# An RWKV layer and an attention layer in one kernel: value loads with 16 copies outermost, later weights moved, and the tail of the time mix in halves

## The edit

The 16 copies of a value row become the outermost dimension of the load, and 8 heads the next. So the key channels are put in the order (copy, head) on the partitions, by permuted weights, vectors and selection matrices, and the first state is laid out to fit. At the start Wg, head_sum, Wo and head_out are loaded later. In the last batch the splitting of the channel mix's first weights on ScalarE moves behind the turned copies of its first input. In the tail of the time mix the scale, the gate, the output's copy and its store go in halves, there are fewer warming products, and VectorE and ScalarE make the shifted and mixed first key input of the channel mix there; its tiles move into space that both phases share. In the attentions the next weights use four stages instead of two, and are split one step earlier.

```diff
             def load_s0(n, par):
                 sp.wait_ge(s0_used.sem, s0_used.all(n - 2))
                 sp.sem_inc(passed.sem, 1)
-                sp.dma_start(s0[par][:, :, :], first_state[n, :, :].rearrange("(c p) s -> p c s", p=P))\
+                sp.dma_start(s0[par][:, :, :], first_state[n, :, :, :])\
                   .then_inc(s0_loaded.sem, 16)
...
                 sp.dma_start(unit[u % RING][:, :, :].rearrange("p s l -> p (s l)"),
-                             src.unsqueeze(1).broadcast_to([HT, S, UW * L])).then_inc(unit_loaded[u % RING].sem, 16)
+                             src.unsqueeze(0).broadcast_to([S, HT, UW * L])).then_inc(unit_loaded[u % RING].sem, 16)
...
-                for tile, name in [(w_proj["g"], "Wg"), (pick, "pick"), (head_sum, "head_sum"), (w_proj["o"], "Wo"),
-                                   (head_out, "head_out")]:
-                    sp.dma_start(tile[:, :, :], weights[name]).then_inc(weights_in.sem, 16)
+                sp.dma_start(pick[:, :, :], weights["pick"]).then_inc(pick_in.sem, 16)
...
+                    if c == 0:
+                        sp.dma_start(w_proj["g"][:, :, :], weights["Wg"]).then_inc(pick_in.sem, 16)
+                    if c == CT - 1:
+                        for tile, name in [(head_sum, "head_sum"), (w_proj["o"], "Wo"), (head_out, "head_out")]:
+                            sp.dma_start(tile[:, :, :], weights[name]).then_inc(weights_in.sem, 16)
...
+            def next_mix():
+
+                xc = bridge.kT
+                dve.wait_ge(next_in.sem, 32)
+                dve.wait_ge(ln.out_done.sem, ln.out_done.all(B))
+                dve.tensor_tensor(bridge.shift[:, :, :], xc[:, :, 0:L], xc[:, :, 1:L + 1], ALU.subtract)\
+                   .then_inc(next_shift_done.sem, 1)
+                dve.wait_ge(next_shift_done.sem, 1)
+                for c in range(CT):
+                    r = dve.scalar_tensor_tensor(bridge.xk[:, c, :], bridge.shift[:, c, :], bridge.vecs[:, 2, c:c + 1],
+                                                 xc[:, c, 1:L + 1], ALU.mult, ALU.add)
+                r.then_inc(next_xk_done.sem, 1)
+                dve.wait_ge(next_xk_hi_done.sem, 1)
+                dve.tensor_tensor(bridge.xk_parts[1], bridge.xk[:, :, :], bridge.xk_parts[0], ALU.subtract)
...
-                gate(n, n % 2)
+                for i in range(2):
+                    dve.wait_ge(last_scaled.sem, i + 1)
+                    tiles = slice(2 * i, 2 * i + 2)
+                    dve.tensor_tensor(yg[:, tiles, :], y_sb[:, tiles, :], gT[n % 2][:, tiles, :], ALU.mult)\
+                       .then_inc((yg_done if i else last_gated).sem, 1)
+                next_mix()
...
-                if not next_batch:
-                    next_weights((0, 1))
...
-                if not next_batch:
-                    next_weights((2, 3))
...
                 if not next_batch:
                     for part in range(2):
                         next_turned_out(part)
+                    next_weights((0, 1, 2, 3))
...
-                norm_scale(n)
-                result_out(n)
-                store(n)
+                for i in range(2):
+                    act.wait_ge(y_normed.sem, y_normed.at(n, i + 1))
+                    for c in (2 * i, 2 * i + 1):
+                        r = act.activation(y_sb[:, c, :], y_sb[:, c, :], ACT.Identity,
+                                           bias=vec["gn_b"][:, c:c + 1], scale=vec["gn_w"][:, c:c + 1])
+                    r.then_inc(last_scaled.sem, 1)
+                act.wait_ge(next_xk_done.sem, 1)
+                act.activation(bridge.xk_parts[0], bridge.xk[:, :, :], ACT.Copy).then_inc(next_xk_hi_done.sem, 1)
+                rows = ps_mix[:, :, :].rearrange("p (t a) l -> p t (a l)", t=TT)
+                for t, (ready, copied, stored) in enumerate([(last_half_out, last_half_copied, last_half_stored),
+                                                             (out_ps, x_added, x_stored)]):
+                    act.wait_ge(ready.sem, ready.all(n) if t else 1)
+                    act.activation(res[:, t, :], rows[:, t, :], ACT.Copy).then_inc(copied.sem, 1)
+                    act.wait_ge(copied.sem, copied.all(n) if t else 1)
+                    act.sem_inc(passed.sem, 1)
+                    act.dma_start(x_out[n, t * P:(t + 1) * P, :], res[:, t, :]).then_inc(stored.sem, 16)
...
+                if n == 0:
+                    pe.wait_ge(weights_in.sem, 16 * 3)
...
+                last = later == 0
                 if t == 0:
-                    pe.wait_ge(yg_done.sem, yg_done.all(n))
+                    pe.wait_ge(*((last_gated.sem, 1) if last else (yg_done.sem, yg_done.all(n))))
...
+                    if last and t == 0 and c == CT // 2:
+                        pe.wait_ge(yg_done.sem, yg_done.all(n))
...
-                pe.wait_ge(weights_in.sem, 16 * 5)
+                pe.wait_ge(pick_in.sem, 16 * 2)
...
                 variance(n, 0)
-                keep_warm(8)
+                keep_warm(4)
                 for i in range(2):
                     spread_rstd(n, i)
                     keep_warm(1)
-                keep_warm(6)
+                keep_warm(2)
                 for t in range(TT):
...
             def mix(n):
                 dve.wait_ge(ln.out_done.sem, ln.out_done.all(n))
-                dve.tensor_tensor(shift[:, :, :], xc[:, :, 0:L], xc[:, :, 1:L + 1], ALU.subtract)\
-                   .then_inc(shift_done.sem, 1)
+                if n > 0:
+                    dve.tensor_tensor(shift[:, :, :], xc[:, :, 0:L], xc[:, :, 1:L + 1], ALU.subtract)\
+                       .then_inc(shift_done.sem, 1)
                 dve.wait_ge(shift_done.sem, shift_done.all(n))
-                for f in "kr":
+                for f in "kr" if n > 0 else "r":
                     dve.wait_ge(mixed_split[f].sem, mixed_split[f].all(n - 1))
                     for c in range(CT):
                         r = dve.scalar_tensor_tensor(mixed[f][:, c, :], shift[:, c, :], vec["fmaa_" + f][:, c:c + 1],
...
             def first():
                 mix(0)
-                mixed_lo(0, "k", k_ps)
...
             def first():
-                mixed_hi(0, "k", k_ps)
...
-        resplit = SplitWeights(ctx, nc, "at_next", sem, next_chunks, 2, shared.stage[:2])
+        resplit = SplitWeights(ctx, nc, "at_next", sem, next_chunks, 4, shared.stage)
...
                 if second_layer == 1:
-                    for i in range(0, 2) if next_layer is None else range(2, 8):
+                    for i in range(0, 4) if next_layer is None else range(4, 8):
                         resplit.sync_load(sp, i)
                 if second_layer == 2:
-                    for i in range(8, 10) if next_layer is None else range(10, 16):
+                    for i in range(8, 12) if next_layer is None else range(12, 16):
                         resplit.sync_load(sp, i)
...
-                    if later > layer and 4 <= s < 7:
-                        for i in (2 * s - 8, 2 * s - 7):
+                    if later > layer and 3 <= s < 6:
+                        for i in (2 * s - 6, 2 * s - 5):
...
                     if later > layer:
+                        if s == 2:
+                            next_weights(n, (8 * layer, 8 * layer + 1), q_ps)
                         if s == 3:
-                            next_weights(n, (8 * layer, 8 * layer + 1), q_ps)
+                            next_weights(n, (8 * layer + 2, 8 * layer + 3), k_ps)
                         if s == 4:
-                            next_weights(n, (8 * layer + 2, 8 * layer + 3), k_ps)
-                        if s == 5:
                             next_weights(n, (8 * layer + 4, 8 * layer + 5), v_ps)
...
+                act.wait_ge(resplit.done.sem, 16)
...
+def key_channels(w):
+
+    return w.reshape(w.shape[:-1] + (CT, HT, S)).swapaxes(-1, -2).reshape(w.shape)
...
-    head_ones = (k[:, None] // S == turned_head[None, :]).astype(np.float32)
+    head_ones = (k[:, None] % HT == turned_head[None, :]).astype(np.float32)
...
+    state = a["ctx_2048"][:, 2:2 + S].reshape(B, CT, HT, S, S)
+    out["first_state"] = np.ascontiguousarray(state.transpose(0, 3, 2, 1, 4).reshape(B, P, CT, S))
```

More of the change, by code:

```diff
@@ L97, in __init__ @@
         self.wk, self.wr_hi = parts[:2], parts[2]
+        self.w_g, xk_parts = twice("w_g", [P, CT, C], [P, 2 * CT, L])
+        self.xk_parts = [xk_parts[:, :CT, :], xk_parts[:, CT:, :]]
+        self.shift = sb("shift", [P, CT, L])
+        self.xk = sb("xk", [P, CT, L])
         self.kT = sb("kT", [P, CT, L + 1])
@@ L307, in time_mix @@
         w_proj = dict(zip("vkr", bridge.w))
-        w_proj.update({f: sb(f"w_{f}", [P, CT, C]) for f in "go"})
+        w_proj.update(g=bridge.w_g, o=sb("w_o", [P, CT, C]))
         w_mix1 = sb("w_mix1", [P, CT, 5 * DM])
@@ L340, in time_mix @@
         vT = sb("vT", [P, CT, L + 1])
-        rT = [sb(f"rT{i}", [P, CT, L]) for i in range(2)]
+        rT = [bridge.xk, sb("rT1", [P, CT, L])]
```

(52 more changed lines are left out.)

## What the kernel has to compute

```python
# time mix (per batch of L=256 positions, C=512 channels, H=32 heads of S=16)
xa = _ln(x, ln1_w, ln1_b)
sx = jnp.concatenate([state[:, i0 + 1][:, None], xa[:, :-1]], axis=1) - xa
...
r = (xr @ Wr.T).reshape(B, L, H, S)
k = (xk @ Wk.T).reshape(B, L, H, S)
v = (xv @ Wv.T).reshape(B, L, H, S)
g = jax.nn.silu(xg @ Wg.T)
s0 = state[:, i0 + 2:i0 + 2 + S].reshape(B, H, S, S)

def step(s, inp):
    k_l, v_l, w_l, r_l = inp
    a = k_l[..., :, None] * v_l[..., None, :]
    out = jnp.einsum('bhs,bhst->bht', r_l, faaaa * a + s)
    s_new = a + w_l[..., None] * s
    return (s_new, out)
...
_, outs = jax.lax.scan(step, s0, seq)
y = outs.transpose(1, 0, 2, 3)
gm = jnp.mean(y, axis=-1, keepdims=True)
gv = jnp.mean((y - gm) ** 2, axis=-1, keepdims=True)
y = ((y - gm) * jax.lax.rsqrt(gv + EPS)).reshape(B, L, C) * gn_w + gn_b
x = x + y * g @ Wo.T
# channel mix
xc = _ln(x, ln2_w, ln2_b)
sxc = jnp.concatenate([state[:, i0][:, None], xc[:, :-1]], axis=1) - xc
xk2 = xc + sxc * fmaa_k
xr2 = xc + sxc * fmaa_r
rr = jax.nn.sigmoid(xr2 @ fWr.T)
kk = jnp.square(jax.nn.relu(xk2 @ fWk.T))
x = x + rr * (kk @ fWv.T)
# then self attention, cross attention (16 heads of 32) and an MLP of 2048
```

## The kernel as it stood

| | us |
|---|---|
| median of 3 runs | 2019.95 (2019.5 to 2020.11) |
| the profiled execution | 2011.88 |
| its span | 2010.1 |
| PE busy in the span | 1845.4 (92%) |
| DVE (VectorE) busy | 1574.6 (78%) |
| ACT (ScalarE) busy | 974.1 (48%) |
| POOL (GpSimd) busy | 485.6 (24%) |
| mean granted TensorE clock | 0.969 of full speed |

### Profiler output for the unedited kernel

One profiled execution on the slowest core, in us unless ns is written; L12 is line 12 of the kernel. 1 busy time (PEld: TensorE's weight loads), 2 busy tenths in 40 slices (PEclk: granted clock), 3 DMA queues, 4 the chain that ended last, 5 costly groups with the idle time before them and its releaser, 6 DMA issues. The chain is left out here.

```text
span 2010.1 us, 34371 instructions
## 1 busy us (share of the span) xinstructions
PE 1845.4 (92%) x12912; PEld 1479.4 (74%) x12912; DVE 1574.6 (78%) x2713; ACT 974.1 (48%) x2385; POOL 485.6 (24%) x237
## 2 busy tenths in 40 slices
PE   9789999999884779989999999999999899999998
PEld 7557667667552368877888887788888688998997
DVE  5799999999996577756777878887888777666664
ACT  4223323323322244457777777877777742323221
POOL 0354454544543200010000111111111022323221
PEclk9999999999996989999999999999999999999999
DMA  6455555545546133220011213111111240000000
GB/s 211 111 126 142 136 131 155 145 127 134 139 129 155 40 108 126 96 78 12 33 38 41 71 49 111 48 49 48 49 48 69 83 144 22 22 22 22 22 22 22
DMA packets 65397, 167.65 MB, mean 83 GB/s; under 512 B 9552, under 2 KB 20688, under 8 KB 56400
## 3 DMA queue, kind: packets, MB, share of 16 engines
q1 hardware_dynamic: 60880, 157.06, 27.1%
q10 hardware_dynamic: 4352, 8.39, 1.2%
HBM read 140.27 MB, written 25.17 MB: 82 GB/s over the span
## 5 line engine op out<-in xcount | busy, mean ns | idle before, releaser
L2022 ACT ACTIVATE at_prob<-at_low,at_low_min 128x256 f32<-128x256 f32 x512 | 253.6, 497 | 163.5 <-DVE at_low_min L1806 157.8
L689 DVE TENSOR_TENSOR_SCAN tm_unit<-tm_wide,tm_unit 128x512 f32<-128x512 f32 x256 | 291.6, 1200 | 8.1 <-POOL tm_unit L819 8.1
L1798 DVE TENSOR_TENSOR at_low<-shared_banks,at_mask_neg 128x512 f32<-128x512 f32 x256 | 164.7, 685 | 139.5 <-PE shared_banks L2171 122.9
L293 PE MATMUL shared_banks<-shared_lnT_hi,shared_w_hi 128*128 128x256 f32 x896 | 260.2, 290 | 5.1 <-ACTq L2570 2.8
L294 PE MATMUL shared_banks<-shared_lnT_lo,shared_w_hi 128*128 128x256 f32 x896 | 254.5, 284 | 0.0
L295 PE MATMUL shared_banks<-shared_lnT_hi,shared_w_lo 128*128 128x256 f32 x896 | 254.5, 284 | 0.0
L1806 DVE CUSTOM_DVE_ANT_0 at_low<-at_low,at_mask_add 128x256 f32<-128x256 f32 x512 | 207.5, 460 | 0.0
L1952 POOL TENSOR_TENSOR at_res<-at_res,at_bo 128x1024 f32<-128x1024 f32 x16 | 38.9, 2429 | 630.1 <-DMA at_res<-x_stage 630.1
L816 POOL TENSOR_TENSOR tm_unit<-tm_unit,bridge_kT 128x2040 f32<-128x2040 f32 x32 | 133.3, 4167 | 211.1 <-DVE tm_unit L700 125.3
L293 PEld LDWEIGHTS shared_banks<-shared_lnT_hi,shared_w_hi 128*128 128x128 f32 x896 | 172.7, 193 | 13.0 <-issue 3.1
L294 PEld LDWEIGHTS shared_banks<-shared_lnT_lo,shared_w_hi 128*128 128x128 f32 x896 | 172.9, 193 | 1.1
(11 more groups left out here) (306 smaller groups left out, 4432.7 us busy)
## 6 DMA issues: line engine op xcount, KB each, us to landing
tm_unit<-v_rows SPq DMA_DIRECT2D x64, 1024.0 KB
at_x<-x_stage SPq DMA_DIRECT2D x16, 512.0 KB
at_res<-x_stage SPq DMA_DIRECT2D x16, 512.0 KB, 3.9
x_stage<-at_res SPq DMA_DIRECT2D x16, 512.0 KB, 2.8
shared_stage<-in_w SPq DMA_DIRECT2D x12, 512.0 KB, 5.0
tm_x<-in_x SPq DMA_DIRECT2D x8, 512.0 KB, 15.1
tm_res<-in_x SPq DMA_DIRECT2D x8, 512.0 KB, 12.6
x_stage<-tm_res ACTq DMA_DIRECT2D x8, 512.0 KB, 13.9
```

What stands on the lines that cost most here:

```text
L293: pe.matmul(out, a[0], b[0], start=start, stop=False)
L689: r = dve.tensor_tensor_scan(buf[:, i, :], decays, buf[:, i, :], 0.0, ALU.mult, ALU.add)
L1798: dve.tensor_tensor(low[h % LIVE][:, :, :], ps_score[h % 2][:, :, :], mask_neg[m][:, :, :], ALU.mult)\
L2022: r = act.activation(prob[h % LIVE][:, t, :], low[h % LIVE][:, t, :], ACT.Exp, bias=low_min[h % LIVE][:, t:t + 1], scale=-1.0, accum_out=r ...
```

## Measured

The kernel now needs 2.7% less time.

The changed kernel takes 1963.87 us (median of 4 runs, 1961.78 to 1973.18) against 2019.72 us before: a ratio of 0.9732 with a 95% interval of 0.97 to 0.9765. The profiled execution took 1965.86 us (span 1964.1), the one before 2011.88; so the two profiles are 46.0 us apart, 8 to 10 less than the timed runs.

The account below looks back on a forecast made before the run. The prediction took VectorE to set the time mix's pace wherever its data is there. Gains of 14 (last batch), 6 (start), 6 (tail and border), 2 (attention weights) and 2 (steady batches) sum to 30 us, giving 1990 us, between 1977 and 2004.

Parts of the forecast that it names:

- The loads: Time mix's value loads: outermost dimension of 8 reaches 8 of 16 engines; with 16 copies a 1 MB load takes about half as long.
- The sign from which the prediction read it: Between 390 and 460 us, value loads hold the transfer engines at a constant share of only 0.53 and 135 GB/s.
- The step that failed: Worth of faster value loads: off the path in steady batches, an estimated 0 to 3 us there, 2 in the sum.
- The start: First scan waits 8.1 us for GpSimd's first value unit; TensorE's projections take over soon, so 6 us gained.
- The last batch: Time mix's last batch: moving the channel-mix weights behind the turned copies removes VectorE's 15.21 us idle; 14 us gained.
- The remark that slow value loads would take some of it back: Last batch: next value loads queue behind 2 MB of weights; if as slow as before, a few us come back.
- The tail and the border: End of time mix: halves save about 2 us and 1 at copy and store, early key input about 4; taken as 6.
- The steady batches: Middle of the time mix: VectorE busy 69.0 of 70 us, so faster loads gain little; 2 us in the sum.
- The attentions and the MLP: Earlier splitting of attention weights: 2 us gained, the term with the fewest rows behind it.
- its slow case: Time mix's 64 units become bound by loads, losing 1 us each with other gains kept: about 2058 us; chance of slower 0.03.
- The rival: Time mix: new order of copies makes value loads slower, so the kernel ends slower; chance of slower 0.03.

## Review

### Why the prediction was wrong in size and right in direction

The kernel got faster by 2.7% (ratio 0.9732, about 54 us) where 1.5% (30 us) was forecast, and the main cause is the order of the value loads. Alone, with nothing else changed, it made the kernel 1.3% faster (1989.71 us, some 26 us); with that order taken out of the changed kernel and all the rest left in, only 0.5% was left (2006.34 us, some 10 us). The two add up to 36; the other 18 or so come only when both are there. Two profiles of the kernel before are used below, one of 2011.88 us, from which the prediction was made, and a second one of 2019.28 us, nearer to its median of 2019.72.

**The loads: right mechanism, wrong value.** The prediction held that the value loads reach 8 of the 16 DMA engines, because 8 heads were outermost. That was right: with the order alone changed, the share from 32 to 45 us went from 0.48 to 0.80 and the rate from 118 to 173 GB/s, and cutting each load into two of 8 copies, with the copies still outermost, took the whole gain away (2016.83 us). The packets show it: 8 at a time before, 16 after. The Trainium skill says it in "DMA: Bandwidth & Descriptors", section "Why a DMA increments its semaphore by 16 and not by 1": the engines that a transfer uses are the largest number up to 16 that divides the slowest dimension on both sides. The cut into two of 8 agrees, with its 53 us. The sign from which the prediction read it was weaker than it seemed. The mean share of a steady batch was 0.53 before and is 0.58 with all engines reached, since the same bytes are moved in nearly the same time: half the engines all the time and all engines half of the time have nearly the same mean.

The step that failed is what the faster loads are worth. They were put at 2 us in the steady batches, because VectorE was 99% busy there, and for a part of 6 us at the start. Alone they took some 26 us off. Against the second profile of the kernel before, that is 12.4 us in the first batch, 3.7 in the six steady ones and 10.4 in the last: the loads are seldom waited for in the middle and lie on the path at both ends. Two other terms were too small as well, the tail by 3 to 4 us and the weights of the attentions by about 5.

**The start: 6 us predicted, 9.6 measured, 13.3 from the second profile.** It was argued that TensorE's projections would take over soon. They do not: the start is a chain of loads and stores on one queue. Two units are loaded, the next values are stored behind them, and only when that store has landed can the next two units be loaded; a turn took 20.3 us, and 15.6 after the change. The new order alone gives 8.7 of the 9.6 us. The weights moved out of the way, which the prediction also counted here, give no more than 0.9 us with the new order, less than the 3.7 us by which two profiles of one kernel differ here; with the old order the moved weights stand between a load and the store that the next load waits for, a turn takes 25.5 us, and the first batch becomes 9 to 13 us slower than before the change. This is most of the 18 us that only both parts together bring (10 to 14 of them, by the one profile or the other). The parts were summed as if they did not touch each other, but they share one queue.

**The last batch: 14 us predicted, 13.0 measured, 16.2 from the second profile.** VectorE's 15.2 us, spent waiting behind ScalarE for the next phase's weights, are gone, as read from the profile. The remark that slow value loads would take some of it back held too: with 8 heads outermost the batch takes 72.1 us instead of 63.0, with GpSimd waiting about 6 us for each of three units. But the stall was itself in good part a child of slow loads, which the prediction did not see: with the new order alone, and the weights split in their old place, VectorE waits 8.0 us instead of 15.2, and with the weights put back in the changed kernel 7.3.

**The tail and the border: 6 us predicted, 9.1 measured, 10.0 from the second profile.** With the tail put back whole and the key input behind the border this stretch took 53.6 us against 43.4. The term was mis-sized: TensorE's idle time at the border fell from 12.1 to 6.1 us, 6 where 4 was taken, and the output starts 8.8 us after the last y's square instead of 12.7 (646.27 to 655.11, and 677.55 to 690.29), some 4 where 2 was taken (there are also fewer warming products ahead of it now, which no run told apart).

**The steady batches: 2 us predicted, 8.7 measured, 6.9 from the second profile.** VectorE does the same work in less time: over the six batches it is busy for 438.7 us instead of 445.8, and for 438.1 with the order alone changed. This is 7.0 of the 8.7 us. The two stretches as wholes, before and after (length, then busy us of each engine, VectorE third):

```profile
141.99:600.52 458.53, 425.76 (x2608) 292.58 (x2606) 445.75 (x390) 150.47 (x268) 224.83 (x97) 0.99 0.54 137
132.43:582.26 449.83, 422.26 (x2608) 291.25 (x2606) 438.73 (x390) 150.24 (x268) 213.49 (x97) 0.99 0.58 139
```

Its shift, once a batch, took 1823 ns on average before and 1200 after (some 4 us in all), and a few products with two inputs from SBUF were drawn out too (some 2.6 us); GpSimd's small copies took 514 ns and 323. The kernel before:

```profile
293.89 4.52 POOL L816 TENSOR_TENSOR tm_unit<-tm_unit,tm_kT 128x2040 f32<-128x2040 f32 x1 [2.44 <-DMA tm_unit<-v_rows]
297.77 1.73 DVE L594 TENSOR_TENSOR tm_shift<-tm_xa 128x1024 f32<-128x1024 f32 x1
298.36 1.20 POOL L819 COPY tm_unit<-tm_s 128x8 f32<-128x8 f32 x1
```

GpSimd, late by 2.44 us for its rows, is still at work when the shift begins, and both the shift and the copy behind it are drawn out. The Trainium skill has a rule for this in "SBUF — State Buffer", section "SBUF: two separate sides": VectorE, where both its inputs are in SBUF, and GpSimd, where it reads SBUF, share a port pair that the one who comes first holds for its whole instruction, and the other waits. The rows agree: GpSimd's multiplication ends 0.64 us after the shift's start, and the shift takes 0.53 us more than its 1.20, while the scans, which take one input from PSUM, last 1.20 us inside a multiplication as outside. So a load that VectorE never waits for still cost it time, through GpSimd; that path stands nowhere in the prediction.

The other 1.7 us are idle time of VectorE, which is not explained. It goes along with the clock of TensorE from kernel to kernel: VectorE is idle for 12.8 us of the six batches before, with 13.7 us at half clock (1.2 GHz) granted to TensorE, for 11.1 with 6.8 after, for 14.9 with 13.8 where the order alone was changed, for 8.8 with 3.4 where everything but the order was, and for 17.7 with 20.1 where the weights' split was put back. No run sets the clock by itself, so it is not shown which of the two follows the other.

**The attentions and the MLP: 2 us predicted, 5.1 and 1.9 measured.** No run isolates it. But all kernels with four stages took 754.0 to 755.8 us in the attentions and 386.0 to 386.7 behind them, and the three profiles with two stages 759.1 to 760.5 and 386.4 to 387.9, so some 4 to 5 us are the stages'. Before, ScalarE waited for a chunk of weights in both switches of layers (for instance 1.52 us at 1230.76), and after the change it waits for none there.

**The reference point.** The prediction's waits were read from the profile of 2011.88 us. The second profile of the same kernel shows 3.7 us more in the first batch and 3.2 in the last, where VectorE's stall was 18.7 us long. So up to 7 of the missing 24 us could not be read from the first profile. Two of the prediction's own sums are also slightly off, and neither changes the outcome: the parts of the tail, 2, 1 and 4 us, add up to 7 where 6 was taken, and its slow case, 2020 less 28 and plus 64, comes to 2056 us and not 2058.

The rival, that the new order makes loads slower, did not come about: no kernel with 16 copies outermost waited for value rows in the six steady batches.

### What to carry to other kernels

Look at the outermost dimension of every large transfer: here one of 8 reached half of the engines. The mean DMA share does not tell (0.53 before and 0.58 after in a steady batch); the share in short slices does, near 0.5 most of the time with half the engines, near 1 and near 0 in turn with all of them. An engine that is 99% busy in the steady state says nothing about the two ends, where the same transfers are waited for; look there at what each load and store on the queue waits for. And parts of a change that use the same queue are not to be added: moving a weight load later made no clear difference with fast loads and cost 9 to 13 us with slow ones.

### What was not expected of the hardware

Loads that reach half the engines delay other transfers as well. The loads of x, behind them on the same queue, took 15.1 us from issue to landing, and 7.5 with the new order alone, though they were not changed; the stores of the time mix's output, which ScalarE issues on a queue of its own, took 13.9 us and then 7.8.
